# New order tables for the two software-pipelined loops of a fused fusion transformer

### Which function is being tuned?

```python
h = _L0_tok_ref(x, L0_tok_W)
h = jnp.concatenate([h, txt], axis=1)
h = h + _L0_attn_ref(_layernorm(h, axis=-1), L0_attn_W_A, L0_attn_W_V, L0_attn_W_proj, L0_attn_b_proj)
h = h + _L0_ffn_ref(_layernorm(h, axis=-1), L0_ffn_in_weight, L0_ffn_in_bias, L0_ffn_out_weight)
h = h + _L1_attn_ref(_layernorm(h, axis=-1), L1_attn_sc_token, L1_attn_W_qkv, L1_attn_W_proj, L1_attn_b_proj)
h = h + _L1_ffn_ref(_layernorm(h, axis=-1), L1_ffn_w_router, L1_ffn_gamma1, L1_ffn_beta1, L1_ffn_w1, L1_ffn_b1, L1_ffn_w2, L1_ffn_b2)
...
logits = jnp.einsum('bnc,ec->bne', x, w_router)
gate, idx = jax.lax.top_k(jnp.swapaxes(probs, 1, 2), cap)
attn = jax.nn.softmax(jnp.einsum('bhqd,bhkd->bhqk', q, k) * scale, axis=-1)
return x + x_mlp2 + x_attn2
```

### Which lines change?

Both tables of words are replaced. Which words there are, how many of each, and the order within a family (all `m` among themselves, all steps of one layer norm, the order in which the ring's banks are used) stay; only how the families are interleaved differs. The tables of offsets, which say to which image a word of a pass belongs, are as they were, as is the code of each step. No instruction is added or removed within a pass.

```diff
--- before.py
+++ after.py
@@ -36,21 +36,21 @@
 
 
 ORDER_1 = (
-    "ln2_1 a m",
-    "s v_0.0 shared s m s v_0.1 m s m",
-    "s m ln2_3 v_1.0 m m s recip s m a s s t2_0",
-    "t2_1 m s p s a m m m s hid0 norm den hid1 spread0 m hid2 hid3 hid4 hid5 m m s proj4_0.0 m proj4_0.1 m proj4_1 s m out_0.0 s ln4_0 ln4_1 s out_0.1 out_0.2 out_0.3 spread1 r a ln4_2 p hab out_1.0 ln4_3 pack2 out_1.1",
-    "s p a",
-    "p t4_0 m s m m s t4_1 s m tok.0 ln3_0 tok.1 s hc m ln3_1 m a m s s m log",
-    "ln3_3 t5_0 exp prob m s s a t5_1",
-    "m t3_0 todram t3_1 m ln1_0 s s m m qk0 qk1 s m qk2 s a s ln1_1 m hx s",
-    "m s m",
-    "m s a prt s ln1_3 r p a a t1_0 t1_1 zv val_0.0",
-    "zs s s val_0.1 s val_1 p s m m pack0 m s zt m s m s m dft_0.0 s m xload s m m dft_0.1 m m dft_1.0 s m m m dft_1.1 m s s a of m s m s a m",
-    "pack1 s s a",
-    "inv_0.0 inv_0.1 inv_1.0 inv_1.1 r a s",
-    "proj_0.0 p",
-    "proj_0.1 proj_1 ln2_0",
+    "m m a ln2_1 s m s",
+    "v_0.0 s shared s v_0.1",
+    "s s m m m ln2_3 v_1.0 m s recip m a s s m t2_0",
+    "t2_1 s s a m m den m s spread0 s hid0 p hid1 m m norm hid2 hid3 hid4 m hid5 proj4_0.0 m proj4_0.1 proj4_1 p s m ln4_0 out_0.0 m spread1 out_0.1 ln4_1 out_0.2 s a ln4_2 r s out_0.3 out_1.0 out_1.1",
+    "a s s p",
+    "pack2 t4_0 hab p m m s m s t4_1 ln4_3 m ln3_0 tok.0 tok.1 s s ln3_1 a m m s log exp",
+    "m ln3_3 s t5_0 hc s m a t5_1 todram prob",
+    "s m t3_0 m ln1_0 m s t3_1 m qk0 qk1 s m m qk2 m m ln1_1 hx",
+    "s m s m",
+    "a prt s s a s s ln1_3 r a t1_0 t1_1 zv s",
+    "val_0.0 a s zs s val_0.1 p p s s val_1 m m m zt s m s m m dft_0.0 s m s xload m m pack0 dft_0.1 m m m s dft_1.0 s m m m dft_1.1 m a of a s s m",
+    "s m s a",
+    "pack1 s inv_0.0 inv_0.1 inv_1.0 inv_1.1 s",
+    "a r proj_0.0 p proj_0.1",
+    "proj_1 ln2_0",
 )
 OFF_1 = {"den": -1, "recip": -1, "spread": -1, "norm": -1, "proj4": -1, "ln4": -1, "hx": -1, "t4": -1, "t5": -1,
          "log": -1, "exp": -1, "prob": -1, "prt": -1, "v": 0, "pack2": 0, "hab": 0,
@@ -58,15 +58,15 @@
          "tok": 2, "ln1": 2, "t1": 2, "zv": 2, "val": 2, "zs": 2, "zt": 2, "dft": 2, "of": 2, "inv": 2,
          "proj": 2, "ln2_0": 2, "ln2": 1, "xload": 3}
 ORDER_2 = (
-    "a m m m v_0.0 s m den m s m pack2 v_0.1 m m s scale0 v_1.0 m scale1",
-    "spread0 s m s m m s s qk0 s spread1 s recip p p qk1 r a s s todram qk2",
-    "a s",
-    "m m m s s m out_0.0 yload s m p m m s a s s p norm m m m out_0.1",
-    "out_0.2 m s m out_0.3 s s pack0 a",
-    "r out_1.0 s out_1.1 s s a",
-    "fin_0.0 s s m a s s p m",
-    "fin_0.1 s p s p a m s s m fin_1.0 s m p s m m s hold end hid0 hid1 pack1 m m m s tload hid2 m m",
-    "a hid3 r hid4 hid5 p",
+    "m a m m s m v_0.0 m v_0.1 den s m m v_1.0 pack2 s scale0 scale1",
+    "spread0 spread1 m s m s recip s p m m s m qk0 s qk1 p a r s todram s qk2",
+    "s",
+    "a m m s s m out_0.0 m m m s a s norm s m pack0 m yload out_0.1 s p p s m",
+    "m m out_0.2 s m s out_0.3 s a",
+    "r p out_1.0 s s out_1.1 s",
+    "fin_0.0 a s s m a s m hold",
+    "s p fin_0.1 s m s p a s s fin_1.0 m s end s hid0 m m hid1 m s m s p m tload m hid2 m",
+    "a p m hid3 r hid4 hid5 pack1",
 )
 OFF_2 = {"den": -1, "recip": -1, "spread": -1, "norm": -1, "fin": -1, "end": -1, "v": 0, "out": 0, "pack2": 0,
          "tload": 0, "hold": -1, "yload": 2, "scale": 1, "qk": 1, "hid": 1, "todram": 1, "pack0": 1, "pack1": 1}
```

### Where does the old version spend its time?

How to read it: one execution, slowest core, us unless ns; L and a number is a source line. 1 busy time by engine, 2 the same in 40 slices (tenths; PEclk the granted TensorE clock), 3 DMA queues, 4 the chain that set the end, 5 groups by cost and what they waited for, 6 DMA issues and landing times. The chain is left out here.

```text
span 1918.3 us, 37564 instructions
## 1 busy us (share of the span) xinstructions
PE 1750.8 (91%) x11436; PEld 1186.0 (62%) x11436; DVE 1226.7 (64%) x3493; ACT 1011.6 (53%) x2406; POOL 395.1 (21%) x642
## 2 busy tenths in 40 slices
PE   5799999999999999999999977789999999999995
PEld 3566667667667666666766743446666666666663
DVE  3366776767767677677777754437767556655662
ACT  1245555555555545555555534346666566656662
POOL 5211131221211213113122111202111112211121
PEclk9899999999999999999999987789999999999997
DMA  4212232231322232223223133223443444443431
GB/s 159 64 33 63 78 80 60 70 95 45 76 83 52 73 79 70 70 65 90 56 70 89 41 86 85 46 72 102 125 117 95 102 111 115 115 124 94 115 99 44
DMA packets 170051, 158.81 MB, mean 83 GB/s; under 512 B 33692, under 2 KB 144168, under 8 KB 169768
## 3 DMA queue, kind: packets, MB, share of 16 engines
q1 hardware_dynamic: 159496, 135.39, 26.5%
q0 software_dynamic: 8960, 20.73, 4.9%
q10 hardware_dynamic: 1440, 0.75, 0.1%
HBM read 89.47 MB, written 58.12 MB: 77 GB/s over the span
## 5 line engine op out<-in xcount | busy, mean ns | idle before, releaser
L1018 ACT ACTIVATE prob<-sps 128x324 f32<-128x324 f32 (+1 forms) x1392 | 562.6, 441 | 371.4 <-PE sps L1440 292.5
L1287 DVE TENSOR_REDUCE mxh<-mps 108x1 f32<-108x324 f32 x1152 | 514.1, 486 | 240.1 <-PE mps L1480 236.9
L1480 PE MATMUL mps<-kpack,qpack 96*108 96x324 bf16 x1728 | 385.8, 293 | 22.8 <-PEq L138 8.1
L1440 PE MATMUL sps<-qpack,kpack 128*128 128x324 bf16 (+1 forms) x1344 | 367.8, 313 | 18.7 <-DMA qpack<-mT 7.9
L1480 PEld LDWEIGHTS mps<-kpack,qpack 96*108 96x108 bf16 x1728 | 213.1, 130 | 145.3 <-issue 43.8
L1461 PE MATMUL aps<-prob,v 128*32 128x324 f32 x2688 | 261.6, 456 | 1.9 <-issue 0.7
L1440 PEld LDWEIGHTS sps<-qpack,kpack 128*128 128x128 bf16 (+1 forms) x1344 | 145.2, 113 | 132.4 <-ACT prob L1018 69.9
L1419 PE MATMUL lin<-yT,w 128*128 128x324 f32 x576 | 185.9, 454 | 11.3 <-ACT g L917 9.4
L830 POOL DMA_DIRECT2D att_d<-av x128 | 68.4, 539 | 536.3 <-ACT av L1032 533.5
L1287 DVE TENSOR_REDUCE mxs<-mps 108x2 f32<-108x392 f32 x288 | 160.4, 557 | 17.3 <-PE mps L1480 15.0
L1419 PEld LDWEIGHTS lin<-yT,w 128*128 128x128 f32 x576 | 103.0, 193 | 58.7 <-issue 28.3
(11 more groups left out here) (161 smaller groups left out, 2456.6 us busy)
## 6 DMA issues: line engine op xcount, KB each, us to landing
qpack<-scr_q SPq DMA_DIRECT2D x96, 243.0 KB, 3.4
kpack<-scr_k SPq DMA_DIRECT2D x96, 121.5 KB, 3.4
scr_q<-piece SPq DMA_DIRECT2D x32, 243.0 KB, 2.9
scr_k<-piece SPq DMA_DIRECT2D x32, 243.0 KB, 3.5
kpack<-scr_k SPq DMA_DIRECT2D x96, 81.0 KB, 3.2
att_d<-av POOLq DMA_DIRECT2D x128, 60.8 KB, 2.4
bc<-rec_d SPq DMA_DIRECT2D x96, 81.0 KB
scr_q<-piece SPq DMA_DIRECT2D x32, 162.0 KB, 3.0
```

The source lines that it names most:

```text
L1018: nc.scalar.activation(prob[0:rows, slot, :], sps[0:rows, n % 2, 0:N], ACT.Exp, scale=SCALE).then_inc(att.exped.sem, 1)
L1287: nc.vector.tensor_reduce(dst, src, AX.X, ALU.max, negate=True).then_inc(att.mps.free["dve"].sem, 1)
L1440: mm(sps[0:rows, n % 2, 0:N], kpack[:, 4 * q + hd, k * att.rows:k * att.rows + rows], qpack[:, 4 * q + hd, :], start=True, stop=True).then ...
L1480: done = mm(bank[0:P, s * SC:s * SC + k1 - k0], qpack[0:6 * D, 4 * q + hd, t * P:(t + 1) * P], kpack[0:6 * D, 4 * q + hd, k0:k1], start=Tr ...
```

### What were the times without the change?

| | |
|---|---|
| median of three runs | 1933.45 us (1932.06 to 1933.48) |
| the profiled execution, its own time | 1920.13 us |
| span of its profile | 1918.3 us |
| TensorE matmul busy (PE) | 1750.8 us, 91% |
| VectorE busy (DVE) | 1226.7 us, 64% |
| ScalarE busy (ACT) | 1011.6 us, 53% |
| GpSimd busy (POOL) | 395.1 us, 21% |
| mean granted clock of TensorE | 0.966 |

### What was predicted before the run?

TensorE was taken to bound both loops. Loop one about -20 us, new waits some +6, loop two -1 to -3, by-products some 5 either way: together about -14 us, giving 1919 us, range 1904 to 1936 us.

### Faster or slower?

Slower: a run takes 5.0% more time than it did.

The changed kernel takes 2026.27 us (median of four runs, 2023.56 to 2034.6) against 1932.76 us before (the three runs above and a fourth of 1927.77 us). The ratio estimated from all of these runs is 1.0497, 95% interval 1.0471 to 1.0523. It is 5% slower. The profiled execution took 2026.27 us, its span is 2024.5 us.

What follows compares the result with a forecast made beforehand.

Steps and rivals of the forecast that it cites:

- Loop two has little to give: -1 to -3 us.: Loop two: TensorE idles only 14.2 us in 470 us, so the new order gains just 1 to 3 us.
- The change can only act through TensorE's idle time.: Both loops: with no instruction added or removed, only TensorE's idle can change, 50.3 us in 990 and 14.2 in 470.
- About 1.1 of the 1.57 us back a pass: Loop one, TensorE's wait before transposes of the maxima: more work between gives back 14 to 16 us over 14 passes.
- Most of the 5.5 us: Loop one, wait before a transpose whose bank ScalarE empties late: more work between `t5_1` and `t3_1` recovers most.
- keeps its 8.6 us: Loop one, wait of `zv`, the router-like product needing transposed tokens from ScalarE: neighbours `t1_1` stay, so 8.6 us stays.
- Some 6 us should come back as new waits.: Loop one: every neighbourhood of words changed, so other words wait anew, returning some 6 us of the gain.
- The woven passes and the start are unplanned by-products, some 5 us either way.: Woven passes and the start, outside the planned gains: they may shift the time by some 5 us either way.
- The sum: Whole kernel: the terms for loop one, new waits, loop two and by-products together make about -14 us.
- The rival named: Some 30 passes: closer `s` or `m` runs delay banks, woven passes lose 5 us, near 1940 us; slower overall had 0.14.

### Why was the prediction wrong?

The prediction was 1919 us with a range of 1904 to 1936 us, faster at 0.72. The kernel took 2026.27 us against 1932.76 us. The main cause is in loop two: bulk loads and stores now stand ahead of a small copy that TensorE needs, and moving the one word that triggers them took the kernel from 2026.27 to 1978.02 us, and its ratio to the kernel before, measured beside each, from 1.0497 to 1.0272.

- **"Loop two has little to give: -1 to -3 us." This is the step that failed.** It read the idle time of TensorE, 14.2 us in 470 us, as all that the change could act on. Small idle time bounds what can be gained, not what can be lost. Between the profiles loop two lost 56 of the 106 us of span. The new table takes a reciprocal of VectorE earlier, so SyncE's loads of it and the large stores behind them come ahead of a small DMA of row maxima on ScalarE's queue. In most passes that copy then takes 5.1 to 5.8 us from issue to landing instead of 2.0 us. TensorE waits 2.2 to 2.9 us for it, and then works for a while at a granted clock of 0.50 (1.2 GHz). With the reciprocal alone put later the kernel took 1978.02 us, the copy landed in 2.0 us, and loop two gave back 44.6 us. With the stores alone held until the copy had landed it took 1977.85 us, and loop two gave back 40.6 us. The other 11 us of loop two stay open. The Trainium skill says, in "DMA: Bandwidth & Descriptors", section "Issuing engines are not separate DMA queues", that DMAs started from ScalarE, SyncE or GpSimd end up on the same 16 DMA engines and interleave there. The trace agrees: ScalarE's copy went from 2.0 to 5.6 us through what SyncE had issued.
- **"The change can only act through TensorE's idle time."** It acts inside its busy time too. In 990 us of loop one the idle time grew by 11 us, while matmuls fell by 3.3%, which is 33 us of work. The Trainium skill says, in "Perfetto Trace Analysis", section "Identifying the Most-Contended Engine", that the busy share of matmuls is no good measure of how close a kernel is to its limit, because pipelined instructions look smaller in the trace. In this trace the busy time fell by 1.2% (939.7 to 928.6 us) and the matmuls by 3.3%, so the busy share told about a third of the loss.
- **"About 1.1 of the 1.57 us back a pass" before the transposes of the maxima.** The direction was right and the size too large: the wait went from 21.7 to 10.2 us, 0.8 us a pass. The prediction saw that VectorE's last step of splitting the maxima held the transposes, but not why that step is long: once a pass it starts while an operation of GpSimd of 1.40 us runs, ends 0.03 us after it, and takes 1.22 us instead of 0.17 us. In the changed kernel it takes 1.30 us. Where it came ahead of GpSimd's operation, with the maxima over half the columns, it took 0.17 us and the wait was gone.
- **"Most of the 5.5 us" of the late bank and "keeps its 8.6 us" for the transposed tokens.** Both were right: the first is gone from the list, the second is 8.1 us.
- **"Some 6 us should come back as new waits."** This term was far too small. New or grown waits in the list are 16.0 us before maxima products, 7.2 us for the normalised attention and 4.8 us for a layer norm, and loop one lost 36 us in 15 intervals. The time lost before maxima products, small waits inside "busy" included, grew by 2.1 us a pass, of 2.5 us in all. With maxima over half the columns the kernel took 1991.14 us and loop one gave back 26 us, so VectorE's time on them weighs; the old table was not run so, and the whole difference is not shown to be this. Two local repairs of the order, made with the reciprocal of loop two put later, did not help: a word of VectorE (`prob`) moved behind a step of the queries and keys gave 1986.27 us, and the old order for one stretch 1977.49 us, against 1978.02 us without them. Which order of words costs loop one its 36 us stays open.
- **"The woven passes and the start are unplanned by-products, some 5 us either way."** The start lost 12.3 us, and the stretch between the loops 1.7 us. The first comes with the new table of loop one; its cause stays open.
- **The sum.** The terms as given, -20, +6 and -1 to -3 us, make -15 to -17 us and not -14. This changes nothing in the outcome.
- **The rival named** was that TensorE waits half a microsecond longer for banks of ScalarE or VectorE in some 30 passes, ending near 1940 us. It had the right sign and a part of the loss in loop one, and not the DMA that decided loop two.
- With the new table of loop one and the old one of loop two the kernel took 1971.16 us against 1927.24 us before, and loop two was at 591.7 us, against 590.4 us before. So what loop one leaves behind does not slow loop two.

### What carries over to other kernels?

When an order of work is changed, look at the small DMAs on the critical path and at what other queues issue in the two or three microseconds ahead of them. The place of one word that TensorE never executes cost 44.6 us of loop two here, by letting bulk loads and stores go first. A forecast that gives each DMA a fixed time to landing cannot see this. And judge an interleaving by matmuls per time or by the length of a pass, since idle time shows only part of a loss.

### What did the runs show of the hardware?

- A copy of 12 rows of 648 bytes took 2.0 us from issue to its last semaphore update where nothing large stood ahead of it. It took 3.2 to 3.7 us behind three `bc` loads of another queue (81 KB each) in 13 of 15 passes with the stores held, and 5.1 to 5.8 us with the large stores ahead as well in 12 of 15 passes of the changed kernel.
- In 13 of the 15 passes of loop two of the changed kernel the granted clock fell to 0.50 between 4.6 and 6.7 us after the issue of this copy, for 3.4 or 6.8 us. In the pass shown TensorE was busy for 1.57 of the 4 us from 1618 to 1622, most of a wait of 2.7 us among them, and six 128x192 matmuls then took 2.13 us instead of 1.14 us. From 1400 to 1870 us the clock's record has 34 us at that level. It has 3.4 us in the kernel whose stores were held, where the waits were at most 0.9 us, and none in the one with the late reciprocal.
- A VectorE step over 108x12 elements (the difference of two f32 tiles, written as bf16) took 0.17 us, but 1.22 to 1.30 us where it started while GpSimd added two tiles of 108x576 in 1.40 us. It ended 0.03 us after GpSimd's operation in all 13 such passes of both kernels.
